# A new global order for the steps of a two-layer kernel (gated slot attention, causal attention, mixture of experts)

### What does this kernel compute?

```python
# x: (32, 256, 128) float32
x = layernorm(x + gated_slot_attention(x))          # "A": 8 heads of 16, 64 slots, two scans over 256 tokens
def ffn(x):
    nx = layernorm(x, ln1_w, ln1_b)
    x = x + causal_attention(nx)                    # "B": 16 heads of 8
    nx2 = layernorm(x, ln2_w, ln2_b)
    gates = top-2 of 8 experts, softmax             # "B": lg, gate, gt, b2
    for e in range(8):                              # "M": up, gelu, down
        h = gelu(nx2 @ fc1_w[e].T + fc1_b[e], approximate=False)
        y = h @ fc2_w[e].T + fc2_b[e]
        moe = moe + y * gates[..., e:e + 1]
    return x + moe
x = layernorm(x + ffn(x))
```

### What was edited?

Only the string SCHEDULE changes. The list of steps is the same, their order is another. The core of the diff, from the start, from B1's end to M1, and around the second fill:

```diff
-A0.proj A1.proj A0.gf B0.fill A0.kt A0.pt0 A1.gf A0.pt1 A0.gp A1.kt F0.s A1.pt0 A0.dk A1.gp A0.y0 A0.y1 A0.kty0
-A0.kty1 A1.y0 A1.pt1 A0.okw0 A0.ok0 A0.kty2 A1.dk A0.okw1 F0.f0 A0.yt0 A0.ok1 F0.f1 A0.softmax0 A0.yt1 F0.f2 A0.vt
-A1.okw0 A1.kty0 A1.y1 A0.softmax1 A0.qet0 A1.kty1 F0.f3 A0.qet1 A0.rm0 A0.r0 A0.r1 A0.rm1 A1.kty2 A1.okw1 A0.ov A1.ok0
-A1.yt0 A0.ms A1.yt1 F0.f4 A1.vt A0.pr A1.ok1 A1.softmax0 A2.proj F0.f5 A0.x1 F0.f6 A1.softmax1 A2.gf A1.qet0 A2.kt
-B0.x1c A2.pt0 F0.f7 F0.f8 B0.nht A1.qet1 A1.r0 B0.pqk A2.pt1 A1.r1 A2.gp A2.y0 A1.rm0 A1.rm1 A2.dk A2.y1 A2.okw0
...
-B1.s6 B1.s7 B1.av1 B1.s8 B1.s9 A3.ov B1.s10 B1.s11 B1.av2 B1.av3 A3.ms B1.tr0 B1.tr1 M0.down11 A3.pr B1.at B1.pr2
-M0.down12 B1.nh2 B2.x1c B1.lg B1.gate M0.down13 M0.down14 B1.gt M0.down15 B1.b2 M1.up0 B2.nht A3.x1 B3.fill M1.up1
-M1.gelu0 M1.gelu1 B2.pqk M1.up2 M1.up3 M1.gelu2 M1.gelu3 B3.x1c M1.gelu4 M1.up4 M1.up5 M1.gelu5 M1.gelu6 M1.up6 M1.up7
-M1.up8 M0.end0 M1.up9 M1.up10 M1.gelu7 M1.gelu8 M1.gelu9 B3.nht M1.up11 M1.up12 M1.up13 M1.up14 B3.pqk M1.up15
-M1.down0 M1.down1 M1.down2 B2.sc0 M1.gelu10 B2.sc1 M1.gelu11 B2.sc2 B2.sc3 M1.gelu12 B2.sc4 M1.down3 B2.sc5 M1.down4
...
-B2.nh2 M1.down15 B3.s8 B3.s9 M2.up0 B3.s10 B2.lg B3.s11 B2.gate M2.gelu0 B3.av2 B3.av3 M2.up1 B2.gt M2.up2 B3.tr0
...
+B0.fill A0.proj A1.proj F0.s A0.gf A0.kt A0.pt0 A1.gf A0.pt1 A0.gp A1.kt A1.pt0 A0.dk A1.gp A0.y0 A0.kty0 A0.kty1
+A0.y1 A0.okw0 A1.pt1 A0.kty2 A0.okw1 A1.dk A1.y0 A1.y1 A1.okw0 A0.ok0 A1.kty0 A1.kty1 A0.yt0 A0.ok1 A0.softmax0 A0.yt1
+A1.ok0 A0.vt F0.f0 A0.softmax1 A1.kty2 A0.qet0 F0.f1 A0.qet1 A0.rm0 A0.rm1 A1.softmax0 A0.r0 A0.r1 F0.f2 A0.ov F0.f3
+A0.ms F0.f4 A0.pr A1.okw1 A0.x1 F0.f5 B0.x1c A2.proj A1.yt0 A1.ok1 F0.f6 A2.gf A2.kt F0.f7 F0.f8 A1.yt1 B0.nht A2.pt0
...
+M0.up7 M0.gelu5 M0.gelu6 M0.gelu7 M0.up8 A3.pt1 M0.gelu8 M0.up9 M0.gelu9 M0.up10 M0.gelu10 M0.gelu11 M0.gelu12 M0.up11
+M0.up12 A3.gp A3.y0 A3.dk A3.y1 M0.up13 M0.up14 A3.kty0 A3.kty1 A3.okw0 A3.ok0 A3.kty2 A3.okw1 M0.gelu13 M0.down0
...
+B1.s1 B1.s2 B1.s3 M0.down9 B1.s4 B1.s5 B1.av0 B1.s6 B1.s7 A3.softmax1 B1.av1 B1.s8 B1.s9 M0.down10 B1.s10 B1.s11
+B1.av2 B1.av3 M0.down11 B1.tr0 A3.qet0 B1.tr1 M0.down12 B1.at M0.down13 B1.pr2 M0.down14 A3.r0 B1.nh2 A3.qet1 B2.x1c
+B1.lg M0.down15 A3.r1 M1.up0 B1.gate A3.rm0 M1.gelu0 B1.gt M1.up1 A3.rm1 B1.b2 M1.gelu1 B2.nht A3.ov M1.gelu2 B2.pqk
+M1.up2 A3.ms M1.up3 M1.gelu3 M1.gelu4 A3.pr M0.end0 M1.gelu5 M1.up4 M1.up5 M1.gelu6 M1.gelu7 M1.up6 A3.x1 M1.gelu8
+M1.up7 M1.up8 M1.up9 B3.x1c M1.gelu9 M1.gelu10 M1.up10 B3.nht M1.up11 M1.up12 M1.up13 M1.up14 M1.up15 M1.down0 B3.pqk
+M1.down1 M1.down2 B2.sc0 B2.sc1 M1.down3 M1.gelu11 M1.gelu12 B2.sc2 M1.down4 M1.gelu13 B2.sc3 B2.sc4 B3.fill M1.down5
...
+B2.nh2 B3.s7 B3.s8 M2.gelu0 M2.up0 B2.lg B3.s9 B3.av1 B3.s10 M2.up1 B2.gate M2.up2 B3.s11 M2.gelu1 B3.av2 B3.av3
...
```

More of the change, by code:

```diff
@@ L69 @@
[L69 to L78, removed]
@@ L89 @@
[L89 to L93, removed]
@@ L94 @@
-M3.up4 M3.up5 M3.up6 M3.up7 M3.up8 M3.up9 M3.up10 M3.up11 M3.gelu10 M3.up12 M2.end0 M3.gelu11 M3.up13 M3.gelu12
-M3.up14 M3.up15 M3.down0 M3.gelu13 M3.down1 M3.down2 M3.down3 M3.down4 M2.end1 M3.down5 M3.down6 M3.gelu14 M3.down7
-M3.gelu15 M3.down8 M3.down9 M3.down10 M3.down11 M3.down12 M3.down13 M3.down14 M3.down15 M3.end0 M3.end1
+B0.fill A0.proj A1.proj F0.s A0.gf A0.kt A0.pt0 A1.gf A0.pt1 A0.gp A1.kt A1.pt0 A0.dk A1.gp A0.y0 A0.kty0 A0.kty1
+A0.y1 A0.okw0 A1.pt1 A0.kty2 A0.okw1 A1.dk A1.y0 A1.y1 A1.okw0 A0.ok0 A1.kty0 A1.kty1 A0.yt0 A0.ok1 A0.softmax0 A0.yt1
@@ new lines @@
+A1.ok0 A0.vt F0.f0 A0.softmax1 A1.kty2 A0.qet0 F0.f1 A0.qet1 A0.rm0 A0.rm1 A1.softmax0 A0.r0 A0.r1 F0.f2 A0.ov F0.f3
+A0.ms F0.f4 A0.pr A1.okw1 A0.x1 F0.f5 B0.x1c A2.proj A1.yt0 A1.ok1 F0.f6 A2.gf A2.kt F0.f7 F0.f8 A1.yt1 B0.nht A2.pt0
+A1.vt A1.softmax1 B0.pqk A1.qet0 A2.pt1 A1.r0 A1.qet1 A1.r1 A2.gp A1.rm0 A2.y0 A2.dk A1.rm1 A2.kty0 A2.y1 A1.ov
+A2.kty1 A2.okw0 A2.kty2 A2.ok0 A2.yt0 A1.ms A2.okw1 A1.pr A2.yt1 B0.sc0 B0.sc1 B0.sc2 B0.sc3 B0.sc4 B0.sc5 B0.sc6
+B0.sc7 B0.sc8 B0.sc9 B0.sc10 A2.vt B0.sc11 A2.softmax0 A2.ok1 A2.rm0 A2.rm1 B0.mt A2.qet0 A2.softmax1 A2.r0 B0.s0
@@ new lines @@
+B0.s1 B0.s2 B0.s3 A2.qet1 B0.s4 B0.s5 A2.r1 A1.x1 B0.av0 A2.ov B0.s6 B0.s7 B0.av1 B0.s8 A2.ms B0.s9 B0.av2 A2.pr
+B0.s10 B0.s11 A3.proj B0.av3 B0.tr0 B0.tr1 B0.at A3.gf A3.kt B0.pr2 A3.pt0 B0.nh2 B0.lg M0.up0 B0.gate M0.gelu0
+M0.gelu1 B1.x1c M0.up1 M0.gelu2 B0.gt M0.up2 A2.x1 B0.b2 M0.up3 M0.up4 M0.gelu3 B1.nht M0.up5 B1.pqk M0.gelu4 M0.up6
+M0.up7 M0.gelu5 M0.gelu6 M0.gelu7 M0.up8 A3.pt1 M0.gelu8 M0.up9 M0.gelu9 M0.up10 M0.gelu10 M0.gelu11 M0.gelu12 M0.up11
+M0.up12 A3.gp A3.y0 A3.dk A3.y1 M0.up13 M0.up14 A3.kty0 A3.kty1 A3.okw0 A3.ok0 A3.kty2 A3.okw1 M0.gelu13 M0.down0
@@ new lines @@
+M0.up15 B1.sc0 B1.sc1 B1.sc2 M0.down1 M0.gelu14 B1.sc3 B1.sc4 B1.sc5 M0.gelu15 M0.down2 B1.sc6 M0.down3 B1.sc7 B1.sc8
+M0.down4 A3.yt0 B1.sc9 B1.sc10 A3.yt1 B1.sc11 M0.down5 M0.down6 A3.vt B1.mt A3.ok1 M0.down7 A3.softmax0 M0.down8 B1.s0
+B1.s1 B1.s2 B1.s3 M0.down9 B1.s4 B1.s5 B1.av0 B1.s6 B1.s7 A3.softmax1 B1.av1 B1.s8 B1.s9 M0.down10 B1.s10 B1.s11
+B1.av2 B1.av3 M0.down11 B1.tr0 A3.qet0 B1.tr1 M0.down12 B1.at M0.down13 B1.pr2 M0.down14 A3.r0 B1.nh2 A3.qet1 B2.x1c
+B1.lg M0.down15 A3.r1 M1.up0 B1.gate A3.rm0 M1.gelu0 B1.gt M1.up1 A3.rm1 B1.b2 M1.gelu1 B2.nht A3.ov M1.gelu2 B2.pqk
@@ new lines @@
+M1.up2 A3.ms M1.up3 M1.gelu3 M1.gelu4 A3.pr M0.end0 M1.gelu5 M1.up4 M1.up5 M1.gelu6 M1.gelu7 M1.up6 A3.x1 M1.gelu8
+M1.up7 M1.up8 M1.up9 B3.x1c M1.gelu9 M1.gelu10 M1.up10 B3.nht M1.up11 M1.up12 M1.up13 M1.up14 M1.up15 M1.down0 B3.pqk
+M1.down1 M1.down2 B2.sc0 B2.sc1 M1.down3 M1.gelu11 M1.gelu12 B2.sc2 M1.down4 M1.gelu13 B2.sc3 B2.sc4 B3.fill M1.down5
+B2.sc5 B2.sc6 M1.gelu14 B2.sc7 M1.down6 M1.gelu15 B2.sc8 M1.down7 B2.sc9 M1.down8 B2.sc10 M1.down9 B2.sc11 M1.down10
+B2.mt M0.end1 M1.down11 M1.down12 M1.down13 M1.down14 B2.s0 B2.s1 B3.sc0 B3.sc1 B3.sc2 B3.sc3 B2.s2 B3.sc4 B3.sc5
@@ new lines @@
+B2.s3 B3.sc6 B2.s4 B3.sc7 B2.s5 B2.av0 B3.sc8 B2.s6 B2.s7 B3.sc9 B3.sc10 B2.s8 B2.s9 B3.sc11 B2.av1 B2.s10 B3.mt
+B2.s11 B2.av2 B2.av3 B3.s0 B3.s1 B2.tr0 B2.tr1 B3.s2 M1.down15 B2.at B3.s3 B3.s4 M1.end0 B2.pr2 B3.s5 B3.av0 B3.s6
+B2.nh2 B3.s7 B3.s8 M2.gelu0 M2.up0 B2.lg B3.s9 B3.av1 B3.s10 M2.up1 B2.gate M2.up2 B3.s11 M2.gelu1 B3.av2 B3.av3
+M2.up3 M2.gelu2 M2.gelu3 B3.tr0 B3.tr1 M2.up4 M2.up5 B2.gt M2.gelu4 M2.gelu5 B3.at M2.gelu6 M2.gelu7 M2.up6 M2.up7
+B3.pr2 M2.gelu8 M2.gelu9 M2.gelu10 M2.up8 B2.b2 M2.up9 M2.up10 M2.up11 M2.gelu11 M2.gelu12 B3.nh2 M2.up12 M2.up13
@@ new lines @@
+M2.up14 M2.gelu13 M2.gelu14 M2.gelu15 B3.lg M2.up15 M3.gelu0 M3.gelu1 M2.down0 M2.down1 M2.down2 M2.down3 M3.gelu2
+M2.down4 M2.down5 M3.gelu3 M2.down6 M2.down7 M2.down8 M3.gelu4 M2.down9 M2.down10 M3.gelu5 M2.down11 M2.down12
+M2.down13 M3.gelu6 M3.gelu7 M1.end1 M2.down14 M2.down15 B3.gate M3.up0 B3.gt M2.end0 M3.gelu8 M3.up1 M3.gelu9 B3.b2
+M3.gelu10 M3.gelu11 M3.up2 M3.up3 M3.up4 M3.gelu12 M3.up5 M3.up6 M3.up7 M2.end1 M3.up8 M3.up9 M3.up10 M3.up11 M3.up12
+M3.up13 M3.up14 M3.up15 M3.down0 M3.down1 M3.gelu13 M3.down2 M3.gelu14 M3.down3 M3.down4 M3.down5 M3.down6 M3.gelu15
@@ L97 @@
+M3.down7 M3.down8 M3.down9 M3.down10 M3.down11 M3.down12 M3.down13 M3.down14 M3.down15 M3.end0 M3.end1
 """
```

### What does the profiler show before the change?

The page is one execution under the profiler, slowest core; times in us unless marked ns, Lnnn a source line. Parts: engine busy times, 40 slices in busy tenths (PEclk is TensorE's granted clock), DMA queues, the critical chain, the costliest instruction groups (busy, mean ns, idle before and its releaser), DMA issues.

```text
span 382.4 us, 7455 instructions; the slowest of 8 cores (372.7 to 382.4 us)
## 1 busy us (share of the span) xinstructions
PE 322.5 (84%) x3110; PEld 239.8 (63%) x3110; DVE 199.3 (52%) x536; ACT 156.3 (41%) x240; POOL 78.1 (20%) x88
## 2 busy tenths in 40 slices
PE   4879998886876887699997977958979879998994
PEld 3435566453654644568876556747866758896794
DVE  1357755934797231655486046774867245244043
ACT  1593226451431595244612640533026556703600
POOL 0695430520250030200040011770000011000000
PEclk9957999986999596859999975989999999999999
DMA  7720000105214000003400000062500000000000
GB/s 186 226 82 2 2 3 1 29 3 58 29 27 203 16 2 0 2 0 43 41 2 4 3 2 0 15 62 29 63 4 15 4 0 2 0 16 0 2 14 15
DMA packets 10974, 11.53 MB, mean 30 GB/s; under 512 B 756, under 2 KB 10036, under 8 KB 10684
## 3 DMA queue, kind: packets, MB, share of 16 engines
q1 hardware_dynamic: 10940, 11.05, 14.4%
HBM read 7.27 MB, written 0.52 MB: 20 GB/s over the span
## 4 chain that ended last, share of the span: by engine, by line
PE 58%; DVE 22%; ACT 8%; POOL 4%; DMA 4%; issue 3%; SPq 0%; POOLq 0%; DVEq 0%
PE ps L514 53%; DVE nmax_attn L1173 4%; POOL arena L1460 3%; DMA arena<-in_x_T 2%; DMA Qst_attn<-mT_attn 1%; ACT L1373 1%; ACT pT_attn L1399 1%; DVE arena L1173 1%; DMA arena<-arena 1%; DVE nh_attn L966 1%; PE ps L618 1%; DVE x L966 1%; ACT L1372 1%; DVE arena L1001 1%; DVE arena L1036 1%
## 5 line engine op out<-in xcount | busy, mean ns | idle before, releaser
L514 PE MATMUL ps<-arena 64*64 64x64 f32 (+10 forms) x1856 | 121.3, 263 | 9.7 <-DVE arena L983 2.7
L514 PEld LDWEIGHTS ps<-arena 64*64 64x64 f32 (+6 forms) x1856 | 102.5, 144 | 25.7 <-issue 14.1
L1434 ACT ACTIVATE arena<-ps 128x512 f32<-128x512 f32 x64 | 38.0, 597 | 42.9 <-PE ps L514 42.9
L514 PE MATMUL ps<-nx2T_attn,fc1s 128*128 128x256 f32 x192 | 51.1, 415 | 0.3 <-ACT arena L1434 0.3
L1264 DVE SCALAR_TENSOR_TENSOR acc<-ps,gatesm,acc 128x128 f32<-128x128 f32 x64 | 22.0, 350 | 49.0 <-PE ps L514 48.9
L514 PEld LDWEIGHTS ps<-nx2T_attn,fc1s 128*128 128x128 f32 x192 | 36.6, 206 | 8.8 <-ACT arena L1434 2.7
L514 PE MATMUL ps<-k_masks 128*128 128x256 bf16 (+1 forms) x96 | 30.8, 321 | 0.0
L514 PE MATMUL ps<-arena,k_gsa 128*32 128x128 f32 (+2 forms) x152 | 22.4, 413 | 7.4 <-DVE arena L1001 6.3
L1399 ACT ACTIVATE pT_attn<-ps 128x512 f32<-128x512 f32 x36 | 20.4, 595 | 13.6 <-PE ps L514 13.3
L1173 DVE TENSOR_REDUCE nmax_attn<-ps 128x2 f32<-128x512 f32 (+1 forms) x36 | 22.2, 679 | 0.2
L514 PEld LDWEIGHTS ps<-arena,k_gsa 128*32 128x32 f32 (+1 forms) x152 | 10.1, 158 | 15.8 <-issue 10.0
(11 more groups left out here) (236 smaller groups left out, 491.2 us busy)
## 6 DMA issues: line engine op xcount, KB each, us to landing
fc1s<-in_fc SPq DMA_DIRECT2D x1, 2048.0 KB
arena<-in_fc SPq DMA_DIRECT2D x1, 2048.0 KB, 8.0
Qst_attn<-parts_attn SPq DMA_DIRECT2D x18, 64.0 KB
Kst_attn<-parts_attn SPq DMA_DIRECT2D x18, 64.0 KB
arena<-arena SPq DMA_DIRECT2D x12, 64.0 KB
k_gsa<-in_k_gsa SPq DMA_DIRECT2D x1, 512.5 KB, 8.0
arena<-in_x_T SPq DMA_DIRECT2D x4, 128.0 KB, 5.0
arena<-in_x_tok SPq DMA_DIRECT2D x4, 128.0 KB, 5.8
```

Source lines behind the costliest of these rows:

```text
L514: return nc.tensor.matmul(o, l, r, start=start, stop=stop, skip_group_check=onto)
L1434: X.activation(hx[:, e, 2 * pair:2 * pair + 2, :].rearrange("p f n -> p (f n)"), bank[6 + (u + 1) % 2], ACT.Gelu)\
```

### What were the times without the change?

| | |
|---|---|
| time, median of 3 runs (lowest to highest) | 384.81 us (381.39 to 395.67) |
| the profiled execution's own time | 384.15 us |
| its span, slowest core (all cores) | 382.4 us (372.7 to 382.4) |
| mean granted TensorE clock, slowest core (all cores) | 0.910 (0.910 to 0.942) |
| busy: TensorE, VectorE, ScalarE, GpSimd | 322.5 (84%), 199.3 (52%), 156.3 (41%), 78.1 us (20%) |
| chain that ended last: PE, DVE, ACT, POOL, DMA, issue | 58, 22, 8, 4, 4, 3% |
| TensorE's wait for B3's normalized input (L758 <- L966) | 3.9 us, once |
| TensorE's wait for the log-gates (L514 <- L1001) | 6.3 us, twice, longest 3.7 us |

### What was predicted before the run?

TensorE was busy 84% of the span, so order would matter only where it waits or its clock drops. Sum: 384.8 + 4 (start) + 1.4 (B3's fill) - 4 (B1's tail) = 386.2 us; predicted 386 us, range 376 to 396.

### What happened to the run time?

The edit cost 0.89% of the run time.

The changed kernel takes 386.09 us (median of 34 runs), the kernel before 384.62 us (34 runs). Some executions of either kernel run one die at a lower clock and take some per cent longer; the medians contain them, every ratio in this document compares the others alone. Here the ratio is 1.0089 with a 95% interval of 1.0067 to 1.0111: slower by 0.9%, some 3.4 us over a kernel before of about 382.6 us. The profiled execution took 386.44 us, with a span of 384.7 us on its slowest core.

A forecast was written before the change was run, and what follows sets the result against it.

The forecast's parts named there:

- the likeliest case: Whole kernel: time within 2% of the kernel before, chance 0.46, against 0.25 for faster and 0.29 for slower by over 2%.
- the direction: Whole kernel: slightly slower, with a sum of 386.2 us from a base of 384.8 us.
- The start: Kernel start: the attention fill delays A0's mask product, A0.pt0 starts 6.3 us later, ScalarE's slack absorbs 2.2; cost 4 us.
- The second fill: B3's fill, now behind B3's root: B3.pqk on VectorE still waits for it, TensorE idles 5.3 us; cost 1.4 us.
- the tail of B1: End of B1: M0's down steps now stand between B1's small steps, where TensorE was idle 5.1 of 20 us; gain 4 us.
- The rest of the reordering: All other moved steps: taken as neutral, with no term in the sum, but making the range wide.
- strongest way to a slower end: Whole kernel: start keeps 6.3 us, second fill costs 1.4, table loads stall TensorE 3, B1's tail gives nothing: 395.5 us.

### Why the time landed within 2% after all, and which steps of the forecast failed

The change is slower by 0.9% because it moves two steps to the head of the order, the attention fill (B0.fill, seven memsets on GpSimd) and the preparation of the fold (F0.s, on VectorE). Together they cost about 11 us. With both at their old places and all else in its new order the kernel took 375.28 us, below the kernel before (ratio 0.9856, interval 0.9767 to 0.9945), against 386.09 us for the change; by the ratios the difference is 9 us. With only F0.s at its old place it took 386.41 us, with only the fill at its old place 385.72 us. Each step alone is enough to hold the start: TensorE's first masked product of sequence 0 (A0.pt0) began at 22.65 us in the change, at 22.50 us with F0.s moved back, at 20.28 us with the fill moved back, and at 12.49 us with both out of the way. The cost is not particular to the new order: the fill at the head of the old one gave 393.37 us, ratio 1.0285.

The forecast was 386 us, with no change over 2% as the likeliest case, and the measured median is 386.09 us. The likeliest case and the direction came. That the time came to a tenth is luck: the forecast added 1.4 us to 384.8 us, while by the ratio the change adds 3.4 us to about 382.6 us, and the terms were off by more than that and cancelled.

**The start, forecast at 4 us.** The mechanism was right: the fill delays the mask product that A0.pt0 needs; it was forecast from 7 us (measured 7.87), with the product done at 21.7 us (TensorE began on it at 22.65). The size was wrong: the traces with and without both steps differ by 12.7 us at A1.kt and by 11.2 us at the end. Three things were missed. (A0 to A3 are the slot attention of the four sequences, B0 to B3 their causal attention, M0 to M3 their experts; A1.kt, B0.mt, B0.at, B0.gt and the like are TensorE's transposes of these names, used as marks in the traces.)

- The base. The forecast took A0.pt0 at 15.4 us from the slowest core of one execution, whose start was late: A1.kt came there at 24.73 us, against a median of 22.9 us over that execution's 8 cores, and at 21.55 and 21.74 us in two other kernels with the same first steps.
- The path. It let 2.2 us of ScalarE's slack absorb part of the delay and had the exponentials of A0.gp 4 us late. They were 6.4 us late (34.53 against 28.08 us), and 9.4 us against the kernel with both steps moved back (25.14 us). A0.pt1 and A0.gp also stand behind A0.pt0 on TensorE and VectorE, and A0.gp's matmuls began at 30.75 us instead of 21.18, 9.6 us late.
- The clock. The forecast had no term for it at the start. On the slowest core TensorE's granted clock was 1.00 up to 15 us, 0.63 from 15 to 20 us, in its 10.2 us wait, and 0.50, or 1.2 GHz, from 20 to 40 us; with both steps moved back the windows from 20 to 30 and from 30 to 40 us had 0.89 and 0.83. The eight matmuls of A0.pt0 took 1.97 us instead of 1.08. Up to A1.kt TensorE was busy 16.99 us instead of 13.60: 3.4 of the 12.7 us are slower matmuls, 9.3 us waiting. The Trainium skill, TensorE: Matmul & The Clock Gate, section "What's actually happening", says that the throttled state is the default and that activity releases it. This trace agrees in that the clock fell while TensorE stood still. The wait is not the only way to it: the kernel before had 0.51 from 20 to 30 us, though its longest wait there was 2.61 us. No run shows why the clock stayed at 0.50 up to 40 us with TensorE busy 8.60 of the last 10 us.

The forecast did not see F0.s at all as a holder. In the change as made it is hidden behind the fill, so this did not alter the sum; it matters for whoever mends only the fill, who gets by the medians 0.4 of the 11 us.

**The second fill, forecast at a cost of 1.4 us, and the tail of B1, forecast at a gain of 4 us.** TensorE waited 3.9 us there before, for B3's normalized input behind the fill, and the forecast put its idle time after the change at 5.3 us. It waited 3.5 us in the kernel after (the query, key and value step of B3, waiting for the fill, held VectorE's expert sums), and 5.1 us and 5.9 us in the two kernels with an earlier start. As for the tail of B1, the stretch between B0.gt and B1.gt did shrink, by 6.0 us, and the next one, up to B2.mt, grew by 6.1 us. The likely reading, from the order, is that A3's last steps moved from the first stretch into the second; no run separated them. For both terms together the forecast had a gain of 2.6 us. From B0.gt to the end the traces give 213.44 us before and 212.80 us after: 0.6 us. With the first 164 steps as before and the rest new, the kernel took 381.77 us, ratio 0.999 (0.9953 to 1.0027), which agrees with nothing gained there.

**The rest of the reordering, forecast as neutral.** It was not. With both head steps at their old places the kernel is 1.4% faster than before, and this takes both halves of the new order: the new order of the first 164 steps, its head steps included, with the old rest behind it took 395.40 us (ratio 1.0335), 2.0 us more than the old order with only the fill at its head; the old order of these steps with the new rest took 381.77 us (ratio 0.999). By the traces the gain is not less waiting. From A1.kt to the end TensorE was busy 306.55 us and idle 47.2 us before, and busy 299.43 us and idle 48.7 us with both steps moved back, with as many matmuls recorded; the mean granted clock was 0.91 and 0.93. As an estimate from these figures, busy time times clock is 279 and 278 us, so the gain is about what the clock gave back. Which steps the clock follows, no run shows.

The largest difference between the marks, 5.1 us less from B0.mt to B0.at, is mostly work put off: TensorE's busy time there fell from 25.84 to 21.96 us, its idle time from 7.73 to 6.51 us. A3's first steps now stand behind B0's attention. In the kernel before they stood inside it, and B0's exponentials stood still on ScalarE for 6.7 us, for which TensorE waited 2.97 us. That A3 is the reason for the difference is read from the traces, not shown by a run that moved A3 alone.

So the sum by the two traces: 9.6 us lost up to A1.kt (12.7 us against the kernel with both steps moved back), 1.8 us less up to B0.mt, 5.1 us less up to B0.at, 0.2 us more up to B0.gt and 0.6 us less in the rest: 2.3 us, the difference of the two profiled spans. The forecast's strongest way to a slower end, 395.5 us, assumed 6.3 us kept at the start, 3 us of stalls by more table loads on ScalarE, and nothing given back. The start lost more than that. The new order has 29 table loads instead of 24, but TensorE's idle time from A1.kt to the end did not grow (47.2 us before, 46.5 us after), and its busy time fell by 6.5 us.

### What carries over to other kernels?

With in-order engines, ask of each step moved to the head what it holds on its own engine, even if its result is needed late. Here two such steps on two engines held the same start, so moving either back gave 0.4 us or nothing and moving both back 11 us: when one mend gives nothing, look in its trace for who holds the place now. A delay at the start of a kernel whose busiest engine has little slack goes through to the end almost one for one (here 12.7 us at the first mark, 11.2 us at the end), and can be followed by comparing the distances between named steps. Put TensorE's busy and idle time beside each distance, as a shorter one can be work moved elsewhere, and look at all cores of an execution, as the slowest alone can mislead by 3 us. An order is cut at a place where both orders have done the same work, or the cut makes a knot of its own.

### What did the runs show of the hardware?

A small VectorE instruction waits out a whole memset of GpSimd. A TENSOR_SCALAR of 128x128 float32 in SBUF (L999 or L1079) took 0.28 us with GpSimd idle (L999 at 29.19 us in the kernel after). Beside a memset it took 1.60 us (before), 3.08 us (after) and 2.98 us (with the fill moved back), and in each case it ended 0.07 to 0.09 us after the memset's end: with the fill moved back at 17.13 + 2.98 = 20.11 us, the memset at 16.52 + 3.51 = 20.03 us. The other cores show the same: on all 8 cores of the kernel before both such instructions took 1.60 to 3.21 us and ended 0.08 to 0.09 us after a memset, and with the fill at the head of the old order, where neither meets a memset, they took 0.28 and 0.23 us on all 8. The TENSOR_TENSOR of the same size just ahead of it, beside the same memset, took 0.29 us. The Trainium skill, SBUF — State Buffer, section "Who interferes with whom", says that a VectorE instruction in a 2-port mode, which tensor_scalar can enter, and GpSimd exclude each other for the whole instruction, and that tensor_tensor meets only GpSimd's reads. The traces agree on both points, with the numbers above. Here the lock was part of F0.s's hold on the start: with the fill moved back, 2.7 us (2.98 - 0.28) of the 5.9 us that TensorE waited there for VectorE's copy of A0.kt on the slowest core; on five of the other cores the instruction took 0.71 to 1.01 us, so there the rest of the hold, F0.s's wait for the attention's constants, weighs more.
